# Moving four pieces of VectorE's work in a gated cross-attention and mixture-of-experts layer

## The chip, the cores and the metric

The kernel runs on one core of one Trainium2 chip. The metric is device time in microseconds, from launch to the last store, as the median of several runs. Engines are named as in the profile: TensorE (PE, with PEld for its weight loads), VectorE (DVE), ScalarE (ACT), GpSimd (POOL) and SyncE (SP). Each engine works its own list of instructions in order; between engines, order is kept by semaphores on which an instruction's engine waits.

## The reference

One layer in float32, over 16 sequences of 128 tokens with 256 features:

```python
x = x + tanh(g_xattn) * attention(layernorm(x), ctx, ctx)   # 16 heads of 16, context of 128 rows
x = x + tanh(g_ffn)   * experts(layernorm(x))               # on the new x
# experts(h): logits = h @ Wg (16 experts); the best 2, softmax over these two
#   sum over the chosen e of gate_e * ((silu(h @ W1[e] + b1[e]) * (h @ W11[e] + b11[e])) @ W2[e] + b2[e])
#   + a shared expert of the same form, hidden width 1024, for every token
```

Both layer norms have no learned scale. The choice of the two experts is exact, so the router's logits are float32 products.

## The kernel before

A sequence is one tile of 128 tokens; two tiles make a pair, and there are eight pairs (`PAIRS`, the last is `LAST` = 7). Attention goes pair by pair. A pair has four slots (`UNITS`, u = 0 to 3), one for each of its two tiles times the two halves of its heads. Behind attention come the first half of the shared expert with the router's tables (positions of every token in a list sorted by expert), then the experts in 47 blocks of 128 sorted rows, then the second half of the shared expert and the sum.

The order of the work is written out by hand. Each engine has a function `pair(j, ...)` (PE line 479, ACT 732, DVE 948, POOL 1276) that says what it does in each slot of pair j. The slots of pair j carry work of its neighbours too: the keys, queries, values and first score products of pair j+1, the first layer norm of pair j+2, and the output projection, second layer norm and router of pair j-1. The middle pairs run in loops (`Fori`): VectorE's and TensorE's loops hold two pairs a turn, ScalarE's and GpSimd's one.

What one pair does, with the names and lines used below:

- **Scores.** GpSimd spreads the keys block by block (`spread_keys`, 1241), TensorE multiplies (`scores`, 431) into the PSUM tile `big`, VectorE takes row maxima (`row_max`, 878), ScalarE makes eight exponentials with their sums (`exps`, 709), VectorE inverts the sums (`row_inv`, 886), GpSimd scales (`normalise`, 1255).
- **Values.** TensorE transposes the probabilities into `mid` (`transpose_probs`, 442), ScalarE copies them out (`copy_probs`, 719), TensorE multiplies with the values (`weigh_values`, 454), ScalarE copies the heads out (`copy_heads`, 725).
- **The bank `work`.** One PSUM bank serves, one after another, project_out(j-1, 0), project_k(j+1), project_out(j-1, 1), project_q(j+1), project_v(j+1), transpose_xf(j-1), project_xnT(j+2) and router(j-1) (lines 402, 417, 461, 468, 396, 475). TensorE may write the next only when the one before has been copied out, and waits for that on semaphores. In slot 3, `project_xnT(j + 2)` waits for `xfT_ready`, and `router(j - 1)` for `xnT_ready`; in the next pair's slot 0, project_out waits for `lg_taken` (the logits copied) and project_k for `o_taken` (the add of project_out to x).
- **First layer norm, two pairs ahead.** VectorE takes mean and variance of a tile (`ln1_stats`, which calls `norm_var`, 843 to 846), GpSimd raises the variance to the power -1/2 (`rstd1`, 1225), VectorE applies both (`ln1_apply`, 855); TensorE transposes (`project_xnT`), VectorE copies (`copy_xnT`, 892).
- **Second layer norm and router, a pair behind.** VectorE adds project_out to x and takes the statistics (`add_attention`, 862 and `norm_var`), GpSimd makes the power (`rstd2`, 1231), VectorE applies (`ln2_apply`, 872), TensorE transposes into `work` (`transpose_xf`, 468), VectorE copies that to `xfT` (`copy_xfT`, 924); TensorE makes the logits (`router`, 475), VectorE copies them (`choose_copy`, 928) and finds the two best experts of each token (`choose`, 934 to 946). GpSimd splits `xfT` into a high and a low part for later (`keep_xfT`, 1261 and 1264).
- **Weights' split.** In pairs 2 to 5 GpSimd also splits a weight matrix for the shared expert, one piece of 128 columns a slot (`split`, 1270 and 1272), and in pair 7 another in larger pieces.

VectorE's dependent steps are chained through the semaphore `dve_step` (`link`, 830); in a loop the count it waits for is an offset to a base that the loop's turn sets (`base`).

Of the kernel before, what the change touches and what calls it, by code (L numbers as in the profile page):

```python
# [21 lines left out]
P = 128  # L22
# [4 lines left out]
ALU = mybir.AluOpType  # L27
# [54 lines left out]
def flamingo_layer(nc, x, ctx_t, attn_w, col_bias, bo, g_xattn, g_ffn, w_gate, up_w, down_w, expert_bias,  # L82
                   bs2, consts, out):
    es = ExitStack()
    with es:
# [613 lines left out]
        def _(act):  # L699
# [22 lines left out]
            def copy_heads(j, u):  # L722
# [3 lines left out]
                    .then_inc(heads_copied, 1)  # L726

            def load_context(j):
                act.wait_ge(v_ps, j)
                act.dma_start(ctxT, ctx_t[j]).then_inc(ctx_loaded, 16)  # L730

            def pair(j, ahead, ahead2):
                for u in range(UNITS):
                    copy_probs(j, u)
                    if u < 2:
                        exps(j, u + 2)
                    elif ahead:
                        exps(j + 1, u - 2)
                    copy_heads(j, u)
                    if u == 2 and ahead2:  # L740
                        load_context(j + 2)
# [4 lines left out]
            exps(0, 1)  # L746
            pair(0, True, True)
            with act.Fori(1, LAST - 1) as j:
                pair(j, True, True)
            pair(LAST - 1, True, False)  # L750
            pair(LAST, False, False)

# [9 lines left out]
            for s in range(4):  # L762
                for c in range(HC):
                    shared_silu(s, c)
            act.wait_ge(gate_exp_in, 1)
# [59 lines left out]
        def _(dve):  # L825
            v = nc.vector
            links = [0, 0]
            base = [0]

            def link(ins):  # L830

                links[0] += 1
                ins.then_inc(dve_step, 1)
                dve.wait_ge(dve_step, base[0] + links[0])

# [15 lines left out]
            def ln1_apply(j, b):  # L851
                dve.wait_ge(ln1_rstd, 2 * j + b + 1)
                if not (isinstance(j, int) and j < 1):
                    dve.wait_ge(xnT_ps, j)
                v.tensor_scalar(xn[:, b, :], x_all[:, 2 * j + b, :], mv1[:, b, 0:1], rs1[:, b:b + 1],
                                ALU.subtract, ALU.mult).then_inc(xn_ready, 1)
# [61 lines left out]

            def copy_xfT(j):
                dve.wait_ge(xfT_ps, j + 1)  # L920
                if not (isinstance(j, int) and j < 1):
                    dve.wait_ge(lg_ps, j)
                    dve.wait_ge(xfT_kept, j)
                v.tensor_copy(xfT[:, :, :].rearrange("p c n -> p (c n)"), work[:, :]).then_inc(xfT_ready, 1)

            def choose_copy(j):
# [20 lines left out]

            def pair(j, slot, ahead, behind, ahead2):
                for u in range(UNITS):
                    if u < 2:  # L950
                        row_max(j, u + 2)
                    elif ahead:
                        row_max(j + 1, u - 2)
                    if u < UNITS - 1:
                        row_inv(j, u + 1)
                    elif ahead:
                        row_inv(j + 1, 0)

                    if behind and u < 2:
                        add_attention(j - 1, u)  # L960
                    if ahead2 and u < 2:
                        ln1_stats(j + 2, u)
                    if ahead and u < 2:
                        (copy_k, copy_q)[u](j + 1)
                    if behind and u < 2:
                        ln2_apply(j - 1, u)
                    if ahead and u == 2:
                        copy_v(j + 1, 1 - slot)
                    if ahead2 and u == 2:
                        for b in range(2):  # L970
                            ln1_apply(j + 2, b)
                    if behind and u == 2:
                        copy_xfT(j - 1)
                    if ahead2 and u == 3:
                        copy_xnT(j + 2)
                    if behind and u == 3:
                        choose_copy(j - 1)
                        choose(j - 1)

# [24 lines left out]
            dve.wait_ge(tanh_ready, 1)  # L1004
            pair(0, 0, True, False, True)
            pair(1, 1, True, True, True)

            before = links[0]
            LINKS = 2 * (2 * 2 + 2 * 2 + 4)
            with dve.Fori(1, LAST // 2) as i:  # L1010
                base[0] = (i - 1) * LINKS
                for q in range(2):
                    pair(2 * i + q, q, True, True, True)
            assert links[0] - before == LINKS, links[0] - before
            base[0] = (LAST // 2 - 2) * LINKS
            pair(LAST - 1, 0, True, True, False)
            pair(LAST, 1, False, True, False)
            def copy_rows(b, p):
# [37 lines left out]
            for b in range(2):  # L1056
                add_attention(LAST, b)
                ln2_apply(LAST, b)
                shared_hidden(0, [b])
            copy_xfT(LAST)  # L1060
            shared_hidden(0, [2])
# [156 lines left out]
        def _(pool):  # L1218
            g = nc.gpsimd

            def rstd1(j, b):
                pool.wait_ge(ln1_var, 2 * j + b + 1)
                if not (isinstance(j, int) and j < 1):
                    pool.wait_ge(xn_ready, 2 * j)
                g.tensor_tensor(rs1[:, b:b + 1], ve1[:, b:b + 1], mhalf[:, :], ALU.pow).then_inc(ln1_rstd, 1)

# [49 lines left out]
            def pair(j, ahead, behind, ahead2, split_first=None):  # L1276
                for u in range(UNITS):
                    if u == 0:
                        spread_keys(j, UNITS - 1)
                    elif ahead:  # L1280
                        spread_keys(j + 1, u - 1)
                    if u < UNITS - 1:
                        normalise(j, u + 1)
                    elif ahead:
                        normalise(j + 1, 0)
                    if behind and u < 2:
                        rstd2(j - 1, u)
                    if ahead2 and u == 1:
                        for b in range(2):
                            rstd1(j + 2, b)  # L1290
                    if u == 2:
                        bias_x(j)
                    if behind and u == 3:
                        keep_xfT(j - 1)
                    if split_first == 0:
                        pool.wait_ge(raw_first_loaded, 16)
                        split(UNITS * (j - 2) + u, raw_first, 0, UNITS * (j - 2) + u, PIECES)
                    if split_first == 1:
                        pool.wait_ge(raw_odd, 16)
                        split(PIECES + u, raw_first, 1, u, UNITS)  # L1300

            pool.wait_ge(half_ready, 1)
            g.memset(dring[:, :, :], 0.0).then_inc(xs_zero, 1)
            for b in range(2):
                rstd1(0, b)
            for b in range(2):
                rstd1(1, b)
            pool.wait_ge(const_loaded, 16)
# [115 lines left out]
```

## Time and profile before

| what | value |
|---|---|
| median of 3 runs | 617.28 us (616.94 to 618.81) |
| the profiled execution | 617.98 us, span 616.2 us |
| PE busy | 562.4 us, 91% of the span |
| PE weight loads busy | 445.0 us, 72% |
| DVE busy | 402.3 us, 65% |
| ACT busy | 213.9 us, 35% |
| POOL busy | 361.5 us, 59% |
| mean granted TensorE clock | 0.980 |

The shares are means over stages that differ. Attention takes the first 197 us or so, the shared expert's first half and the tables go on to about 227 us, the experts follow. A matmul's end is modelled, so a busy TensorE says where it had work, not that it was at its peak; the idle time ahead of an instruction, and what ended it, is the more useful column. In the chain that ended last, TensorE has 75% of the span, VectorE 13%, GpSimd 4% and ScalarE 2%.

### The profile page before, as it was taken

How to read it: one execution, taken by the hardware profiler on the slowest of the kernel's cores; microseconds unless marked ns; L12 is line 12 of the kernel's file. 1: busy time of each engine (PE TensorE's matmuls, PEld its weight loads, DVE VectorE, ACT ScalarE, POOL GpSimd, SP SyncE). 2: the span in 40 equal slices, each digit the busy share in tenths (PEclk: the TensorE clock that was granted, in tenths of full speed). 3: DMA queues.
4: the chain of work that ended last, by engine and by line, in shares of the span. 5: the costliest groups of instructions: out<-in, count | busy, mean ns of one | idle time of the engine just before them, and what ended most of it. 6: DMA issues, size and time to landing. Idle time of an engine off the chain costs nothing.

```text
span 616.2 us, 11682 instructions
## 1 busy us (share of the span) xinstructions
PE 562.4 (91%) x3146; PEld 445.0 (72%) x3147; DVE 402.3 (65%) x861; ACT 213.9 (35%) x740; POOL 361.5 (59%) x264
## 2 busy tenths in 40 slices
PE   5789889889887899968999899999999999989997
PEld 4356656656656678856888677888888888868786
DVE  5467777777655583375777878777787765323763
ACT  0677776776786111111222112222222222111110
POOL 4477798898879317780556965585585500057700
PEclk9799999999998999997999999999999999989999
DMA  7562000000020602241455695557558210123303
GB/s 247 234 252 79 28 27 18 26 26 23 20 78 18 236 20 104 103 161 42 157 196 198 208 310 197 196 196 270 198 172 288 85 43 27 36 69 105 102 26 118
DMA packets 32320, 76.05 MB, mean 123 GB/s; under 512 B 4896, under 2 KB 21408, under 8 KB 29344
## 3 DMA queue, kind: packets, MB, share of 16 engines
q1 hardware_dynamic: 12944, 51.52, 23.3%
q10 hardware_dynamic: 16272, 15.74, 8.1%
q0 software_dynamic: 3072, 8.39, 4.3%
q8 instruction: 17, 0.28, 0.2%
q14 instruction: 15, 0.12, 0.1%
HBM read 54.93 MB, written 18.61 MB: 119 GB/s over the span
## 4 chain that ended last, share of the span: by engine, by line
PE 75%; DVE 13%; issue 6%; POOL 4%; ACT 2%; DVEq 1%; ACTq 0%; POOLq 0%
PE mid L646 13%; PE big L627 7%; PE big L629 7%; PE big L628 7%; PE work L402 5%; PE big L549 4%; PE big L551 4%; PE big L550 4%; PE last L567 4%; PE work L567 4%; PE mid L637 3%; PE big L431 3%; PE work L417 2%; PE mid L442 2%; PE work L611 2%
## 5 line engine op out<-in xcount | busy, mean ns | idle before, releaser
L1270 POOL TENSOR_TENSOR u_hi<-arena,const 128x2048 fp32r<-128x2048 f32 x16 | 57.6, 3601 | 88.0 <-PE big L629 74.9
L772 ACT ACTIVATE arena<-arena 128x512 f32<-128x512 f32 x47 | 29.6, 630 | 199.7 <-DVE arena L1147 199.7
L709 ACT ACTIVATE arena<-big,nmax 128x128 f32<-128x128 f32 x256 | 90.3, 397 | 5.2 <-DVE nmax L878 5.0
L646 PE MATMUL mid<-dring,arena 128*128 x376 | 89.1, 380 | 0.8 <-issue 0.8
L627 PE MATMUL big<-u_hi,xsT_hi 128*128 x188 | 82.6, 440 | 1.7 <-issue 1.7
L1272 POOL TENSOR_TENSOR u_lo<-arena,u_hi 128x2048 fp32r<-128x2048 f32 x16 | 77.5, 4843 | 1.3
L1255 POOL TENSOR_TENSOR arena<-arena,rinv 128x1024 f32<-128x1024 f32 x32 | 60.7, 1896 | 24.6 <-DVE rinv L886 24.1
L629 PE MATMUL big<-u_hi,xsT_lo 128*128 x188 | 74.5, 396 | 0.0
L628 PE MATMUL big<-u_lo,xsT_hi 128*128 x188 | 74.2, 395 | 0.0
L646 PEld LDWEIGHTS mid<-dring,arena 128*128 128x128 f32 x376 | 67.8, 190 | 8.6 <-issue 1.2
L1155 DVE TENSOR_TENSOR arena<-arena 128x512 f32<-128x512 f32 x47 | 73.2, 1557 | 0.2
L1147 DVE TENSOR_TENSOR arena<-big,bring 128x512 f32<-128x512 f32 x47 | 32.5, 691 | 61.7 <-PE big L629 61.7
L709 ACT ACTIVATION_READ_ACCUMULATOR arena<-big,nmax 128x1 f32 x256 | 60.8, 237 | 0.0
L759 ACT ACTIVATE arena<-big,bias 128x512 f32<-128x512 f32 x32 | 21.9, 687 | 106.4 <-PE big L551 99.7
L549 PE MATMUL big<-xfT_hi,u_hi 128*128 128x512 f32 x128 | 52.7, 412 | 4.1 <-DVE arena L1033 4.1
L1033 DVE SCALAR_TENSOR_TENSOR arena<-big,bias,arena 128x512 f32<-128x512 f32 x32 | 23.8, 750 | 43.5 <-ACT arena L759 42.7
L878 DVE TENSOR_REDUCE nmax<-big 128x8 f32<-128x1024 f32 x32 | 39.0, 1222 | 17.9 <-PE big L431 16.6
L551 PE MATMUL big<-xfT_hi,u_lo 128*128 128x512 f32 x128 | 50.5, 394 | 0.0
L550 PE MATMUL big<-xfT_lo,u_hi 128*128 128x512 f32 x128 | 50.4, 393 | 0.0
L719 ACT ACTIVATE arena<-mid 128x512 f32<-128x512 f32 x64 | 35.0, 597 | 41.2 <-PE mid L442 40.6
L1361 POOL DMA_INDIRECT xf_all<-sorted_y,pos x16 | 15.2, 951 | 56.1 <-DMA sorted_y<-arena 51.6
L1337 POOL DMA_INDIRECT sorted_x<-xf_all,pos x32 | 31.1, 973 | 26.9 <-DVE pos L1119 17.4
(133 smaller groups left out, 1105.5 us busy)
## 6 DMA issues: line engine op xcount, KB each, us to landing
arena<-up_w_dram SPq DMA_DIRECT2D x16, 1024.0 KB, 7.6
bring<-expert_bias_dram SPq DMA_DIRECT2D x16, 640.0 KB, 5.2
dring<-down_w_dram SPq DMA_DIRECT2D x18, 512.0 KB, 3.3
sorted_y<-arena ACTq DMA_DIRECT2D x47, 128.0 KB, 1.8
arena<-sorted_x ACTq DMA_DIRECT2D x43, 128.0 KB, 2.3
sorted_x<-dring SPq DMA_DIRECT2D x3, 1536.0 KB, 8.4
dring<-up_w_dram SPq DMA_DIRECT2D x2, 1024.0 KB, 4.9
xf_all<-xfs SPq DMA_DIRECT2D x16, 128.0 KB, 2.0
```

The source lines that it names most:

```text
L549: mm(big[:, c % 2, w, :], w_hi, x_hi[k], start=(k == 0), stop=False)
L550: mm(big[:, c % 2, w, :], w_hi, x_lo[k], start=False, stop=False)
L551: i = mm(big[:, c % 2, w, :], w_lo, x_hi[k], start=False, stop=(k == DC - 1))
L627: mm(big[:, p, w, :], x_hi, u_hi[:, slot, o:o + HID], start=(k == 0), stop=False)
L628: mm(big[:, p, w, :], x_hi, u_lo[:, slot, o:o + HID], start=False, stop=False)
L629: i = mm(big[:, p, w, :], x_lo, u_hi[:, slot, o:o + HID], start=False, stop=(k == DC - 1))
L646: i = mm(mid[:, 1, 0:D], gT[:, p, c, :], dring[:, slot, c * D:(c + 1) * D], start=(c == 0), stop=(c == HC - 1))
L709: i = nc.scalar.activation(probs[:, u % 2, h, :], big[:, u % 2, h // 4, (h % 4) * CTX:(h % 4 + 1) * CTX], ACT.Exp, bias=nmax[:, u % 2, h:h ...
L1155: v.tensor_tensor(gg[:, p, :], sl[:, p, :], hb11[:, p, :], ALU.mult).then_inc(g_ready, 1)
L1255: g.tensor_tensor(probs[:, u % 2, :, :], probs[:, u % 2, :, :], rinv[:, u % 2, :].unsqueeze(2).to_broadcast([P, HG, CTX]), ALU.mult).then_ ...
L1270: g.tensor_tensor(u_hi[:, slot, n], source[:, n], ones, ALU.mult).then_inc(hi_done, 1)
L1272: ins = g.tensor_tensor(u_lo[:, slot, n], source[:, n], u_hi[:, slot, n], ALU.subtract)
```

## The change

- `copy_xfT` moves from VectorE to ScalarE. In a pair it stands in slot 2 behind `copy_heads`; for the last pair it stands behind two of the shared expert's SiLUs.
- `choose` of pair j-1 moves from slot 3 of pair j to slot 2 of pair j+1, behind `copy_v`; `choose_copy` stays. In the last pair the one left over is done in slot 3 as before.
- `ln1_stats` of both tiles moves from slots 0 and 1 of pair j (for j+2) to slot 3 of the pair before; `ln1_apply` moves from slot 2 to slots 0 and 1, one tile in each, behind `copy_k` and `copy_q`.
- `rstd1` makes both tiles' powers in one instruction, in slot 0 in place of two in slot 1.
- VectorE's loop over the middle pairs is written out, since its pairs now differ at the ends.

TensorE's list is unchanged. The diff, cut a little:

```diff
@@ ScalarE
+            def copy_xfT(j):
+                act.wait_ge(xfT_ps, j + 1)
+                if not (isinstance(j, int) and j < 1):
+                    act.wait_ge(lg_ps, j)
+                    act.wait_ge(xfT_kept, j)
+                nc.scalar.activation(xfT[:, :, :].rearrange("p c n -> p (c n)"), work[:, :], ACT.Copy).then_inc(xfT_ready, 1)
...
-            def pair(j, ahead, ahead2):
+            def pair(j, ahead, ahead2, behind):
                 for u in range(UNITS):
                     copy_probs(j, u)
...
                     copy_heads(j, u)
+                    if u == 2 and behind:
+                        copy_xfT(j - 1)
                     if u == 2 and ahead2:
                         load_context(j + 2)
...
             for s in range(4):
                 for c in range(HC):
+                    if s == 0 and c == 2:
+                        copy_xfT(LAST)
                     shared_silu(s, c)
@@ VectorE
             def ln1_apply(j, b):
-                dve.wait_ge(ln1_rstd, 2 * j + b + 1)
+                dve.wait_ge(ln1_rstd, j + 1)
...
-            def pair(j, slot, ahead, behind, ahead2):
+            def pair(j, slot, ahead, behind, ahead2, behind2, ahead3):
...
                     if behind and u < 2:
                         add_attention(j - 1, u)
-                    if ahead2 and u < 2:
-                        ln1_stats(j + 2, u)
                     if ahead and u < 2:
                         (copy_k, copy_q)[u](j + 1)
+                    if ahead2 and u < 2:
+                        ln1_apply(j + 2, u)
                     if behind and u < 2:
                         ln2_apply(j - 1, u)
                     if ahead and u == 2:
                         copy_v(j + 1, 1 - slot)
-                    if ahead2 and u == 2:
-                        for b in range(2):
-                            ln1_apply(j + 2, b)
-                    if behind and u == 2:
-                        copy_xfT(j - 1)
+                    if behind2 and u == 2:
+                        choose(j - 2)
                     if ahead2 and u == 3:
                         copy_xnT(j + 2)
                     if behind and u == 3:
                         choose_copy(j - 1)
-                        choose(j - 1)
+                        if not ahead:
+                            choose(j - 1)
+                    if ahead3 and u == 3:
+                        for b in range(2):
+                            ln1_stats(j + 3, b)
...
+            for b in range(2):
+                ln1_stats(2, b)
-            with dve.Fori(1, LAST // 2) as i:
-                base[0] = (i - 1) * LINKS
-                for q in range(2):
-                    pair(2 * i + q, q, True, True, True)
+            for j in range(2, PAIRS):
+                pair(j, j % 2, j < LAST, True, j + 2 < PAIRS, True, j + 3 < PAIRS)
@@ GpSimd
-            def rstd1(j, b):
-                pool.wait_ge(ln1_var, 2 * j + b + 1)
+            def rstd1(j):
+                pool.wait_ge(ln1_var, 2 * j + 2)
...
-                g.tensor_tensor(rs1[:, b:b + 1], ve1[:, b:b + 1], mhalf[:, :], ALU.pow).then_inc(ln1_rstd, 1)
+                g.tensor_tensor(rs1[:, :], ve1[:, :], mhalf[:, :].to_broadcast([P, 2]), ALU.pow).then_inc(ln1_rstd, 1)
...
-                    if ahead2 and u == 1:
-                        for b in range(2):
-                            rstd1(j + 2, b)
+                    if ahead2 and u == 0:
+                        rstd1(j + 2)
```

## Rows read from the trace of the kernel before

**Rows 1.** Stretches: us, busy PE, PEld, DVE, ACT, POOL (instructions), clock, DMA, GB/s.

```profile
124.18:146.91 22.73, 20.51 (x160) 13.87 (x161) 17.58 (x54) 16.68 (x79) 20.50 (x25) 1.00 0.08 23
...
sum 114.05, PE 102.53 PEld 69.41 DVE 86.69 ACT 83.54 POOL 99.45; mean PE 20.51 PEld 13.88 DVE 17.34 ACT 16.71 POOL 19.89
```

**Rows 2.** Waits in 55.39:169.44: who waited for whom, us, times, longest.

```profile
PE work L402 <- DVE x_all L862: 5.4, 5, 1.4
...
PE work L475 <- DVE arena L892: 1.5, 5, 0.4
...
PE work L396 <- DVE xfT L924: 1.1, 4, 0.3
```

**Rows 3.** Chain that ended last, in order of time: start us, us, what.

```profile
130.02 0.68 DVE xfT L924
...
135.28 1.16 DVE chosen L944
```

**Rows 4.** TensorE's timeline, one stretch: start us, us, operation, [idle before it <-releaser].

```profile
124.18 1.13 PE L431 MATMUL big<-arena 64*128 64x512 f32 x4 [0.58 <-DVE arena L907]
...
129.42 1.13 PE L431 MATMUL big<-arena 64*128 64x512 f32 x4
...
130.83 0.65 PE L396 MATMUL work<-const,arena 128*128 128x128 f32 x4 [0.28 <-DVE xfT L924]
...
132.64 1.16 PE L475 MATMUL work<-wg_pad,xfT 128*128 128x128 f32 x8 [0.29 <-DVE arena L892]
...
138.36 1.99 PE L402 MATMUL work<-arena 128*128 128x256 f32 x8 [1.00 <-DVE x_all L862]
...
146.91 1.13 PE L431 MATMUL big<-arena 64*128 64x512 f32 x4 [0.57 <-DVE arena L907]
```

**Rows 5.** ScalarE's timeline, slot 2; last, line 719: ns min/median/max, first and last start.

```profile
127.71 1.08 ACT L719 ACTIVATE arena<-mid 128x512 f32<-128x512 f32 x2 [2.78 <-PE mid L442]
...
131.43 0.43 ACT L725 ACTIVATE arena<-last,bias 128x128 f32<-128x128 f32 x1
...
L719 ACT ACTIVATE arena<-mid x64: 591/597/667, 25.5 to 195.4; 128x512 f32<-128x512 f32 x64
```

**Rows 6.** VectorE's timeline, pairs 1 and 5; last, line 855: ns min/median/max.

```profile
50.64 1.23 DVE L878 TENSOR_REDUCE nmax<-big 128x8 f32<-128x1024 f32 x1 [0.45 <-PE big L431]
...
127.97 2.12 DVE L855 TENSOR_SCALAR arena<-x_all,mv,rs 128x256 f32 x2
...
133.83 0.19 DVE L928 COPY logits<-work 128x32 f32<-128x32 f32 x1 [1.25 <-PE work L475]
...
136.54 1.23 DVE L878 TENSOR_REDUCE nmax<-big 128x8 f32<-128x1024 f32 x1
...
139.08 0.43 DVE L843 BATCH_NORM_STATS2 stats<-x_all 128x6 f32 x1
...
139.77 0.15 DVE L846 TENSOR_SCALAR ve<-mv 128x1 f32<-128x1 f32 x1
...
141.28 0.46 DVE L872 TENSOR_SCALAR xfs<-x_all,mv,rs 128x256 f32 x1
...
142.03 1.22 DVE L878 TENSOR_REDUCE nmax<-big 128x8 f32<-128x1024 f32 x1 [0.30 <-PE big L431]
...
L855 DVE TENSOR_SCALAR arena<-x_all,mv,rs x16: 403/887/1364, 5.7 to 151.5; 128x256 f32<-128x256 f32 x8, 128x256 f32 x8
```

**Rows 7.** GpSimd's timeline, pairs 1 and 5.

```profile
49.96 1.14 POOL L1241 TENSOR_TENSOR arena<-arena,head_mask 128x512 f32<-128x512 f32 x1 [0.91 <-DVE arena L899]
...
123.08 1.22 POOL L1225 TENSOR_TENSOR rs<-ve,mhalf 128x1 f32<-128x1 f32 x2
...
128.62 1.32 POOL L1250 TENSOR_TENSOR x_all<-x_all,arena 128x512 f32 x1
...
141.13 0.45 POOL L1272 TENSOR_TENSOR u_lo<-dring,u_hi 128x128 fp32r<-128x128 f32 x1
```

**Rows 8.** Chain that ended last, behind the last stretch.

```profile
177.41 1.90 POOL arena L1255
```

More of the change, by code:

```diff
@@ L746, in _ @@
             exps(0, 1)
-            pair(0, True, True)
+            pair(0, True, True, False)
             with act.Fori(1, LAST - 1) as j:
-                pair(j, True, True)
-            pair(LAST - 1, True, False)
-            pair(LAST, False, False)
+                pair(j, True, True, True)
+            pair(LAST - 1, True, False, True)
+            pair(LAST, False, False, True)
             def shared_silu(s, c):
@@ L826, in _ @@
             v = nc.vector
-            links = [0, 0]
-            base = [0]
+            links = [0]
             def link(ins):
@@ L833, in link @@
                 ins.then_inc(dve_step, 1)
-                dve.wait_ge(dve_step, base[0] + links[0])
+                dve.wait_ge(dve_step, links[0])
             def carry():
@@ L917, in copy_v @@
                               bank[:, :].rearrange("p (s a c) -> p s a c", a=2, c=DH)).then_inc(v_copied, 1)
[L919 to L924, printed above, removed]
             def choose_copy(j):
@@ L1004, in _ @@
             dve.wait_ge(tanh_ready, 1)
[L1005 to L1009, printed above, removed]
-            with dve.Fori(1, LAST // 2) as i:
-                base[0] = (i - 1) * LINKS
-                for q in range(2):
-                    pair(2 * i + q, q, True, True, True)
[L1014 to L1017, printed above, removed]
+            for b in range(2):
+                ln1_stats(2, b)
+            pair(0, 0, True, False, True, False, True)
+            pair(1, 1, True, True, True, False, True)
+            for j in range(2, PAIRS):
+                pair(j, j % 2, j < LAST, True, j + 2 < PAIRS, True, j + 3 < PAIRS)
             def copy_rows(b, p):
@@ L1059, in _ @@
                 shared_hidden(0, [b])
-            copy_xfT(LAST)
             shared_hidden(0, [2])
@@ L1303, in _ @@
             g.memset(dring[:, :, :], 0.0).then_inc(xs_zero, 1)
[L1304 to L1307, printed above, removed]
+            rstd1(0)
+            rstd1(1)
             pool.wait_ge(const_loaded, 16)
```

## The prediction

> **What bounds the kernel now.** I read the busy times by stretch first, then the waits, the chain that ended last, and the order of work of one pair on each engine. The change touches the attention stage and its tail only. The stretches to look at are those from one pair's first score product for its successor (scores(j+1, 0), the mark S below) to the next pair's: five such stretches, for j = 1 to 5, are 114.05 us together, and in a typical one of 22.73 us TensorE is busy 20.51, GpSimd 20.50 and VectorE 17.58 [rows 1]. So TensorE is nearest the limit and waits a little; the question is where. The waits say it: in the five stretches it waits 5.4 us ahead of project_k for o_taken (the add of project_out, VectorE), 1.5 ahead of the router for copy_xnT, and 1.1 ahead of project_xnT for copy_xfT [rows 2]. The chain goes the same way: copy_xfT, then choose, whose last step took 1.16 us [rows 3]. In one stretch: S at 124.18, project_xnT at 130.83, router at 132.64, project_k at 138.36, S again at 146.91 [rows 4]. From S to 130.83 and from 138.36 to 146.91 TensorE's own order rules; between these, VectorE's list does.
>
> **The copy of the second norm's transposes, now ScalarE's.** TensorE's list is not changed: in slot 3 project_xnT(j+2) still waits for xfT_ready, since both use the bank `work`. On VectorE the copy ended at 130.02 + 0.68 = 130.70, and TensorE went on 0.13 later [rows 3, 4]. ScalarE works its list in order, and the copy now stands behind copy_probs(j, 2), the eight exponentials of exps(j+1, 0) and copy_heads(j, 2). These begin at 127.71, when the transposes of slot 2 arrive, which is fixed from S by TensorE; the exponentials end where copy_heads starts, at 131.43, and copy_heads ends at 131.43 + 0.43 = 131.86 [rows 5]. A copy of 128x512 out of PSUM on ScalarE is in the trace: 0.60 us [rows 5]. So the copy ends at 132.46, and with the same 0.13 project_xnT starts at 132.59 in place of 130.83: 1.76 us late, in each of five pairs (1 to 5; pair 0 has no copy, pairs 6 and 7 no project_xnT). That adds 8.8 us. From below, two copies take 1.08 us, so the second costs 0.48: five times 0.12 less, 0.6. From above nothing more: its other waits, lg_ps and xfT_kept, are a pair old.
>
> What it gives back: everything behind project_xnT is late as well, so VectorE has caught up. The waits ahead of the router (1.5 in all) and of project_k (5.4 in all) go [rows 2]. 8.8 - 6.9 = **+1.9 us**. The wait of 0.28 ahead of project_xnT is inside the 1.76. What is left is TensorE's own work and one chain through ScalarE, so nothing that leaves VectorE elsewhere can give back more. In pair 6 the router waits for the copy instead, about a microsecond, but from there to the end of attention GpSimd's list leads (it starts at normalise(7, 0), 177.41, which needs only VectorE's maxima and the exponentials, both ahead of that copy) [rows 8]: 0. The last copy stands between two SiLUs and finds ScalarE idle: 0.
>
> **Statistics a slot sooner.** ln1_stats(j+3) now stands in slot 3 behind choose_copy. The logits' copy starts at 133.83, 1.19 behind the router's start, and takes 0.19; one tile's statistics take from 139.08 to 139.77 + 0.15, 0.84 us; two end 3.06 behind the router. Then comes the row maximum, and in the trace project_k followed the start of that maximum by 138.36 - 136.54 = 1.82 [rows 4, 6]. So project_k can start 4.88 behind the router; TensorE alone needs 138.36 - 132.64 - 1.00 (one of the five waits) = 4.72. A wait of 0.16 comes back in four pairs (j + 3 exists up to j = 4): **+0.6 us**, between 0 and that.
>
> **ln1_apply in slots 0 and 1.** It leaves slot 2, where two took 2.12 us [rows 6]; that was slack for row_max and copy_xnT and is counted above. In slot 0 it stands between copy_k and ln2_apply. There ln2_apply started at 141.28 and the next row maximum at 142.03, after 0.30 us of idling [rows 6]. One more such operation takes 0.40 us at least, but its range goes to 1.36 [rows 6]: the slow ones lie beside long GpSimd operations (127.97 to 130.09, with a bias_x from 128.62 [rows 7]), so the two engines seem to lock each other out. The row maximum leads to add_attention(j, 1), for which project_q waits with no room. If all goes freely the maximum is 0.05 to 0.1 late; if the second of the two operations is held by spread_keys, which copy_k itself releases and which takes 1.04 to 1.14, it is 0.95 late. In pairs 2 to 5 GpSimd mostly does short pieces of the split at that time (0.45 us at 141.13 [rows 7]), beside which ln2_apply took 0.46, hardly more than free. I take 0.25, near that row: **+1.0 us** for four pairs (0 to 3.8). In pair 1 there are no pieces: spread_keys ran from 49.96 to 51.10, right at ln2_apply's time [rows 7], so ln2_apply would end at about 51.45 where the row maximum started at 50.64 [rows 6]: **+0.8 us** (0 to 0.9).
>
> The Trainium skill, page "SBUF — State Buffer", section "SBUF: two separate sides", says that VectorE and GpSimd share a pair of ports as an exclusive lock: whichever starts first holds it for a whole instruction and the other is fully blocked. By that rule alone the second operation loses to spread_keys in every pair, which is the second rival below; the 0.46 beside a split piece shows that it need not meet a long holder.
>
> **choose a pair later, one power for two tiles, VectorE's loop written out.** choose(j-2) takes the room that ln1_apply leaves behind copy_v; it has until the next score product ends, and no engine waits for it: 0. It was the largest piece ahead of project_k, but that wait is counted as gone already. The power: two took 1.22 us, and one of twice the width costs between half and all of that [rows 7]; GpSimd idles 2 us in a stretch of 22.73, so it saves 0 on the path, and it now stands in slot 0, where ln1_apply needs it: a risk inside the 0.95. The loop's turn on VectorE made one of the five waits at project_k 1.4 us long; it is in the 5.4.
>
> **Sum.** 1.9 + 0.6 + 1.0 + 0.8 = +4.3 us. The profiled execution took 617.98 us (span 616.2 and 1.8 around it), 0.70 over the median of 617.28; from itself it goes to 622.3, from the median to **621.6 us**. Behind attention all waits for its last tile, so the shift passes on unchanged. Ends: 1.3 with the cheap copy and nothing from the ports or the statistics, 7.2 with every term at its top.
>
> **Rivals.**
> 1. *Only the fixed part shows.* ScalarE's late copy and the waits it swallows nearly cancel, and the statistics and ports cost nothing: +1.3 to +1.9, 618.9 us, which is no change. For it: ln2_apply hardly suffers in the loop. Against: two more VectorE steps stand where 0.30 us was free. 25%.
> 2. *The ports.* ln2_apply loses to spread_keys in every pair: 1.9 + 0.6 + 3.8 + 0.8 = +7.1, 624.4 us. For it: the 2.12 us of two ln1_applies beside GpSimd. Against: the short pieces. 14%.
> 3. *Faster.* VectorE was the limit, and its list loses copy_xfT, choose and ln1_apply between S and project_k. If TensorE then waits nowhere, 5.4 + 1.5 + 1.1 = 8.0 us go: 609.3 us. GpSimd would allow it. It decides at the end of scores(j+1, 1), 129.42 + 1.06 = 130.48 [rows 4]: if xfT is copied by then, this rival holds. Against it stands ScalarE's order, by which the copy begins 1.4 us behind that point. 9%.
>
> **Numbers.** The forecast holds with 52%, on its own from 620 to 623.5 us. What a measurement here can tell from no change is about 0.3%, 1.85 us. Slower: 52 + 14 + 2 of the first rival, 68%. Same: 23 of the first rival and 1 of the third, 24%. Faster: 8%. The range from 618.0 to 624.8 leaves out the third rival, the lowest of the first and the top of the second, about 18%.
>
> **What would show it.** In the profile after, TensorE waits some 2 us ahead of project_xnT in pairs 1 to 5, released by ScalarE's write of xfT, which starts right behind copy_heads; the waits ahead of the router and most of those ahead of project_k are gone; S to S is 23.2 to 23.7 us; VectorE has more idle time and the chain goes through the exponentials. ln1_apply or ln2_apply at 1 us or more in slot 0 would show the ports. I am wrong if xfT_ready comes ahead of the exponentials' end, if TensorE does not wait there, or if the stretches fall under 22 us.

## The result: 0.6% slower, and the profile after

The changed kernel takes 621.01 us (median of 20 executions, 619.38 to 623.51) against 617.38 for the kernel before on the same chips (20 executions): a ratio of 1.0058, with a 95% interval of 1.0040 to 1.0076, or +3.6 us. Its profiled execution took 619.98 us (span 618.2), that of before 617.98 (616.2).

The page's busy times and the first line of its chain, of the changed kernel:

```profile
PE 561.7 (91%) x3146; PEld 445.3 (72%) x3147; DVE 394.8 (64%) x853; ACT 216.5 (35%) x748; POOL 358.5 (58%) x256
...
PE 77%; DVE 8%; issue 5%; POOL 5%; ACT 4%; ACTq 0%; DVEq 0%; POOLq 0%
```

VectorE is 7.5 us less busy, and its share of the chain has fallen from 13% to 8%; ScalarE's has risen from 2% to 4%. VectorE was relieved, and the kernel is not faster.

The five stretches that [rows 1] sum up, in the changed kernel (columns as there):

```profile
55.57:78.48 22.91, 20.33 (x161) 13.91 (x161) 13.77 (x43) 16.69 (x78) 17.61 (x19) 1.00 0.07 24
...
101.39:124.37 22.98, 20.39 (x160) 13.88 (x161) 16.59 (x53) 17.02 (x80) 20.20 (x23) 1.00 0.08 23
124.37:148.77 24.40, 21.82 (x161) 15.50 (x161) 16.57 (x54) 17.13 (x80) 20.22 (x23) 0.93 0.08 22
...
sum 115.90, PE 103.13 PEld 71.04 DVE 78.12 ACT 84.61 POOL 96.98; mean PE 20.63 PEld 14.21 DVE 15.62 ACT 16.92 POOL 19.40
```

The sum went from 114.05 to 115.90. But one stretch is 1.5 us longer than the others and has a granted clock of 0.93; without that, the five are only 0.4 us longer than before. The waits in the same stretches, as in [rows 2], with every row of PE that has a microsecond or more (PE's matmuls, not its weight loads):

```profile
PE work L396 <- ACT xfT L733: 9.4, 5, 1.9
...
PE big L431 <- DVE arena L917: 2.3, 4, 0.6
```

The waits for VectorE ahead of the router and of project_k are gone, and project_xnT waits 1.9 us for ScalarE in each of five pairs: 9.4 us in place of 5.4 + 1.5 + 1.1 = 8.0. The timelines of ScalarE and of TensorE in the last of the stretches, which answer [rows 4, 5]:

```profile
156.00 0.42 ACT L725 ACTIVATE arena<-last,bias 128x128 f32<-128x128 f32 x1
156.25 0.66 ACT L733 ACTIVATE xfT<-work 128x512 f32<-128x512 f32 x1
```

```profile
154.00 1.13 PE L431 MATMUL big<-arena 64*128 64x512 f32 x4
157.04 0.65 PE L396 MATMUL work<-const,arena 128*128 128x128 f32 x4 [1.91 <-ACT xfT L733]
...
158.48 1.16 PE L475 MATMUL work<-wg_pad,xfT 128*128 128x128 f32 x8
...
163.05 1.99 PE L402 MATMUL work<-arena 128*128 128x256 f32 x8
```

The copy starts right behind copy_heads, ends at 156.91, and project_xnT follows 0.13 later. From there to the end of the stretch at 171.47 no matmul waits for VectorE; what is left of such waits is the second row above, 0.6 us ahead of S in the four other stretches, as in the kernel before.

Finer windows around the long stretch, same columns, show where its 1.5 us are:

```profile
130.00:132.00 2.00, 0.74 (x4) 0.00 (x0) 1.64 (x4) 2.00 (x13) 1.83 (x4) 1.00 0.32 34
132.00:134.00 2.00, 1.35 (x7) 1.36 (x8) 0.44 (x3) 0.52 (x2) 1.79 (x2) 0.68 0.25 97
134.00:136.00 2.00, 2.00 (x11) 2.00 (x10) 0.44 (x1) 1.14 (x3) 1.83 (x3) 0.50 0.00 0
136.00:138.00 2.00, 2.00 (x26) 1.20 (x24) 1.17 (x8) 2.00 (x13) 1.83 (x4) 0.96 0.00 0
```

TensorE is idle for most of 130 to 132, in the wait for ScalarE; then its granted clock is at 0.50, the 1.2 GHz level, until about 136. No fall of this kind lies in the five stretches of before.

### The profile page after: what moved, and what is told of

It reads as the page before. It is cut to its first block, busy times and chain, and to the rows that moved or that the text cites. A ratio compares the mean times of both kernels' runs of the same rounds, so it can differ in the third digit from the quotient of the medians.

```text
span 618.2 us, 11561 instructions
## 1 busy us (share of the span) xinstructions
PE 561.7 (91%) x3146; PEld 445.3 (72%) x3147; DVE 394.8 (64%) x853; ACT 216.5 (35%) x748; POOL 358.5 (58%) x256
## 4 chain that ended last, share of the span: by engine, by line
PE 77%; DVE 8%; issue 5%; POOL 5%; ACT 4%; ACTq 0%; DVEq 0%; POOLq 0%
PE mid L646 13%; PE big L627 7%; PE big L629 7%; PE big L628 7%; PE work L402 5%; PE big L549 4%; PE big L551 4%; PE big L550 4%; PE last L567 4%; PE work L567 4%; PE big L431 3%; PE mid L442 3%; PE mid L637 3%; ACT arena L709 2%; PE work L417 2%
## 5 line engine op out<-in xcount | busy, mean ns | idle before, releaser
L768 ACT ACTIVATE arena<-big,bias 128x512 f32<-128x512 f32 x32 | 21.9, 687 | 103.6 <-PE big L551 96.9
```

## The experiments

Two theories stood after the result. **A**: the time goes where the prediction put it, into ScalarE's late copy, and the rest of the change is nearly neutral. **B**: something else in the change (the first norm's new places, the written-out loop, GpSimd's order) carries the loss or hides a gain. One table for all runs; each kernel's ratio is to the kernel before on the same chip. "Six" is the time from the first instruction of project_v in pair 0 to that in pair 6, six stretches, in the profiled execution; "wait" is TensorE's longest for a copy or an add in the last five of them; "falls" are those of the granted clock to 0.50; "clock" is the mean granted clock over all of a kernel's executions that have one on record (for before, 84 of them on four chips).

| kernel | median us | ratio [95%] | six | falls of the clock in them | wait | clock |
|---|---|---|---|---|---|---|
| before | 617.38 | 1 | 134.8 | 0 | 1.4 | 0.983 |
| before, run again | 617.62 | 1.0001 [0.9984, 1.0019] | 134.8 | 0 | 1.4 | |
| changed kernel | 621.01 | 1.0058 [1.0040, 1.0076] | 137.2 | 1 | 1.9 | 0.978 |
| changed kernel, profiled again | 619.65 | one execution | 137.3 | 1 | 1.9 | |
| copy_back_on_vector | 619.47 | 1.0060 [1.0039, 1.0082] | 135.4 | 0 | 1.3 | 0.981 |
| copy_alone_on_scalar | 621.88 | 1.0090 [1.0071, 1.0109] | 141.5 | 2 | 1.9 | 0.978 |
| copy_and_statistics_replaced | 623.38 | 1.0119 [1.0090, 1.0148] | 141.5 | 1 | 2.6 | 0.981 |
| loop_written_out | 613.59 | 0.9952 [0.9934, 0.9970] | 131.4 | 0 | 0.9 | 0.984 |
| written_out_copy_on_scalar | 621.91 | 1.0069 [1.0037, 1.0101] | 138.3 | 1 | 1.9 | 0.978 |
| written_out_first_norm | 621.73 | 1.0071 [1.0043, 1.0098] | 139.0 | 1 | 2.4 | 0.978 |
| compare_delayed | 617.01 | 0.9995 [0.9973, 1.0016] | 133.8 | 0 | 1.0 | 0.983 |
| written_out_half_queries | 610.95 | 0.9896 [0.9859, 0.9933] | 128.7 | 0 | 0.9 | 0.984 |
| wait_filled | 623.96 | 1.0129 [1.0104, 1.0154] | 141.5 | 0 | 0.6 | 0.984 |
| wait_filled_four | 625.08 | 1.0133 [1.0111, 1.0154] | 141.4 | 0 | 0.6 | 0.983 |

From the first project_v of pair 6 to the end of the span all profiles need 443.9 to 447.4 us, before and changed kernel 445.7 both: the change acts within attention.

**Control and second profile.** The kernel before was run once more as a control, and the changed kernel profiled once more.

> The kernel before once more, unchanged, for the place of its clock falls and as a control. In the profiles so far attention is only about 1 us longer in the changed kernel where TensorE runs at its full clock, but the times differ by 3.6. Theory (the rest is TensorE's clock, which falls to its lower level in stretches of a few us, at other places in other executions, and costs time only where TensorE has work): this execution shows falls at other places than the first one, fewer of them where TensorE is busy, and its time lies 1 to 3 us under 618. Rival (the falls stand at the same places in every execution of a kernel): the same falls and the same 618 us.

> The changed kernel once more, unchanged, for a second look at its clock falls. Theory: stretches S to S of 22.9 us wherever no fall lies in them, one or more falls in attention or the experts at other places than in the first look; 619.5 to 623.5 us. Rival (something in attention itself differs between executions): a stretch of over 23.3 us without a fall.

The control is at 1.0001. The second profile of the changed kernel has the same stretches within 0.1 us and the same fall of the clock at the same place, so the trace above is no accident of one execution. Both expectations of falls at other places missed: the control's falls start within 0.4 us of those of the first profile, only the one at 189 us, behind the six stretches, is missing, and its time is 618.4 us, not 1 to 3 us under 618.

**The copy back on VectorE**, all else as changed:

```diff
 # VectorE's pair(), slot 2
                     if behind2 and u == 2:
                         choose(j - 2)
+                    if behind and u == 2:
+                        copy_xfT(j - 1)
 # ScalarE's pair()
-                    if u == 2 and behind:
-                        copy_xfT(j - 1)
```

> The changed kernel with one part undone: the copy of xfT is VectorE's again, in slot 2 behind choose. Theory (ScalarE's copy, behind the eight exponentials, makes TensorE wait 1.9 us ahead of project_xnT): the wait shrinks to some 0.3 to 0.6 us, a stretch from S to S goes from 22.9 to about 22.3 us, and the time to 616 to 617 us, under the kernel before. Rival 1 (the moved statistics and ln1_apply cost the time, by the ports): the wait goes but the time stays at 620 to 621. Rival 2 (the added time is TensorE's clock falling at another place, whoever copies): stretches shorter, but the time stays within 1 us of 621.

A miss: 619.5, slower than before. The wait for ScalarE is gone, and VectorE's own list is late at two other places. Its timeline in one stretch:

```profile
128.74 1.25 DVE L942 CAST idxf<-idx 128x4 f32<-128x4 uint32 x1
130.03 0.38 DVE L943 TENSOR_TENSOR chosen<-const,idxf 128x64 f32<-128x64 f32 x1
130.44 0.69 DVE L923 COPY xfT<-work 128x512 f32<-128x512 f32 x1
...
141.82 0.48 DVE L854 TENSOR_SCALAR arena<-x_all,mv,rs 128x256 f32<-128x256 f32 x1 [1.28 <-POOL rs L1221]
```

A cast of 128x4 takes 1.25 us beside GpSimd's bias_x, and the copy starts at 130.44 behind it (bias_x is GpSimd's add of a bias to x); project_xnT waits 0.65 us for it. Then ln1_apply waits 1.28 us for the one power, which lies behind a normalise on GpSimd; the row maximum and the add to x come behind it, and project_q waits 1.29 us for that add. So the rest of the change is not neutral: theory A as it stood falls. (The six stretches are only 0.6 us longer than before, the median 3.7 us by the ratio; the difference is not explained.)

**Only the copy, loop kept:** before, with the copy_xfT lines of the diff alone.

> The kernel before with one part done: only the copy of xfT is ScalarE's. Theory: project_xnT is 1.76 us late, and choose still stands between the router and project_k, which therefore gives nothing back; a stretch takes about 24.2 us, the five together 7 us more, the time 624 us: more than the whole change. Rival (the copy's place does not matter, or VectorE's freed time pays for it): 617 to 619 us.

The time is some 2 us below what was expected, the mechanism as expected: three stretches without a fall take 23.1 to 23.9, project_xnT waits 9.4 us for ScalarE, and the waits for o_taken are not swallowed wholly (2.9 of 5.4 us are left). The copy alone costs more than the whole change.

**Another order of VectorE's list:** copy back on VectorE, choose in slot 0, statistics in slot 2, copy_xnT ahead of row_max.

```diff
 # VectorE's pair()
+                        if ahead2 and u == 3:
+                            copy_xnT(j + 2)
                         # row_max
...
                         add_attention(j - 1, u)
+                    if behind2 and u == 0:
+                        choose(j - 2)
...
-                    if behind2 and u == 2:
-                        choose(j - 2)
+                    if ahead3 and u == 2:
+                        for b in range(2):
+                            ln1_stats(j + 3, b)
+                    if behind and u == 2:
+                        copy_xfT(j - 1)
```

> A version of the changed kernel after the theory: the copy of xfT is VectorE's in slot 2, with both ln1_stats ahead of it where VectorE waits for the transposes; copy_xnT stands ahead of the row maximum in slot 3; choose stands in slot 0 between add_attention and copy_k, where VectorE waits for project_k. Theory: TensorE's waits ahead of project_xnT, the router and project_k go almost wholly, a stretch takes 21.1 to 21.7 us, the time 609 to 613 us. Rival 1 (the ports: choose and ln1_apply are held by GpSimd in slot 0 and make copy_k and project_q late): 22.3 us or more a stretch, 615 to 618 us. Rival 2 (GpSimd, busy 20.2 of 22.9 us, becomes the bound): some 22 us, with GpSimd hardly idle.

A miss of over 10 us. choose ends at 144.16 in slot 0 (its compare held for 0.95), copy_k comes late by that, and the power that ln1_apply needs later still, so that TensorE waits up to 2.6 us ahead of project_q. VectorE's timeline:

```profile
143.21 0.95 DVE L943 TENSOR_TENSOR chosen<-const,idxf 128x64 f32<-128x64 f32 x1
144.21 0.88 DVE L898 TENSOR_SCALAR arena<-work,bias 128x256 f32<-128x256 f32 x2
147.14 0.48 DVE L854 TENSOR_SCALAR arena<-x_all,mv,rs 128x256 f32<-128x256 f32 x1 [2.05 <-POOL rs L1221]
```

This theory, that the list needs only a better order, went no further. What was left to test was each part by itself.

**Only the loop written out:**

```diff
-            with dve.Fori(1, LAST // 2) as i:
-                base[0] = (i - 1) * LINKS
-                for q in range(2):
-                    pair(2 * i + q, q, True, True, True)
+            for j in range(2, LAST - 1):
+                pair(j, j % 2, True, True, True)
```

> The kernel before with one part done: VectorE's loop over the middle pairs is written out, nothing moved. Theory: the loop's turn (0.46 us) goes, waits against constants are 0.1 us shorter at a few places: 615.5 to 617, same or slightly faster than before. Rival (the longer program costs VectorE time in fetching): 618 us or more, with VectorE idle for no released wait.

More than expected: 0.9952, 3.0 us faster than before, and of the parts run by themselves it is the only one that gains. A turn of the loop costs 0.46 us (23.2 against 22.7 in the stretch that holds it); the six stretches lose 3.4. Where the rest comes from, first in VectorE's timeline (before, then written out):

```profile
111.78 0.16 DVE L943 CAST idxf<-idx 128x4 f32<-128x4 uint32 x1
112.08 1.15 DVE L944 TENSOR_TENSOR chosen<-const,idxf 128x64 f32 x1
113.80 1.23 DVE L878 TENSOR_REDUCE nmax<-big 128x8 f32<-128x1024 f32 x1 [0.57 <-DVE chosen L944]
```

```profile
111.98 0.23 DVE L944 TENSOR_TENSOR chosen<-const,idxf 128x64 f32<-128x64 f32 x1
112.44 1.22 DVE L878 TENSOR_REDUCE nmax<-big 128x8 f32<-128x1024 f32 x1 [0.23 <-PE big L431]
```

and then in GpSimd's (before, then written out):

```profile
111.89 1.27 POOL L1264 TENSOR_TENSOR xfT_lo<-xfT,xfT_hi 128x512 f32 x1 [0.17 <-POOL xfT_hi L1261]
```

```profile
112.02 1.32 POOL L1260 TENSOR_TENSOR xfT_lo<-xfT,xfT_hi 128x512 f32 x1 [0.17 <-POOL xfT_hi L1257]
```

In the loop, choose's compare comes 0.19 us behind GpSimd's subtract and lasts to that one's end, 1.15 us; written out it comes 0.04 us ahead of the subtract and takes 0.23. The row maximum stands behind it, and the add that project_k waits for behind that: three stretches take 21.9 us in place of 22.7, 23.2 and 22.7, the middle one with the turn in it. In the other two of the five the compare still starts 0.05 us behind the subtract (at 67.50 and 155.71), lasts 1.30, and project_k still waits 0.9 and 0.8 us; where the compare is short that wait is gone.

**That compare 0.2 us later:** the written-out loop with two linked memsets of one column ahead of it.

```diff
+                for _ in range(2):
+                    link(v.memset(carrier[:, :], 0.0))
                 link(v.tensor_tensor(chosen[...],
```

> The kernel before with the loop written out, and two tiny memsets of one column, each waited for, ahead of choose's last step, the compare with two inputs: some 0.2 us of VectorE's time a pair. Theory (written out, the compare starts 0.04 us ahead of GpSimd's subtract of xfT and takes 0.23 us; in the loop it started 0.2 us behind it and was held to the subtract's end, 1.15 us): the compare is held again, takes 0.9 to 1.2 us, project_k waits about 1 us more, a stretch goes back to 22.7 us and the time to 616.5 to 618 us. Rival (the loop itself, its registers and its turn, was the cost): the compare stays short, 0.2 us a pair more, 614.5 us.

As expected: 0.9995, no gain left that can be told from none, 22.7 us a stretch; of the 3.4 us of the six stretches 2.4 are gone, and what stays is about the loop's turn and small waits. The compare's durations in the profile (ns, lowest, median, highest):

```profile
L946 DVE TENSOR_TENSOR chosen<-const,idxf x8: 224/1046/1136, 66.0 to 212.9; 128x64 f32<-128x64 f32 x8
```

0.2 us of work costs 0.8 us a stretch, since the compare now starts behind the subtract. That is the rule the prediction weighed for ln1_apply, of the Trainium skill, "SBUF — State Buffer", section "SBUF: two separate sides": the ports that VectorE and GpSimd share go to whichever starts first, for a whole instruction, and the rule is for those VectorE instructions that run in a two-port mode or have two inputs in SBUF. The trace agrees here, with 0.23 against 1.15 us for one instruction, the compare, which has two inputs.

**Written out, and only the copy on ScalarE:** the two edits together.

> The kernel before with VectorE's loop written out and, of the moves, only the copy of xfT on ScalarE. Theory (the written-out loop gains some 3.3 us, and the copy behind the exponentials loses more than that): project_xnT is 1.6 to 1.8 us late, the router's and project_k's waits have little left to give back (0.2 and 0.1 us), so a stretch goes from 21.9 to 22.9 to 23.3 us and the time from 613.6 to 619 to 621 us: the copy alone explains the changed kernel's time. Rival (the first norm's and choose's moves make the changed kernel slow, the copy is covered): 614 to 616 us.

The mechanism is as expected, and four stretches without a fall take 22.8 to 23.7 us; the time, 621.9, is 0.9 above the range and about the changed kernel's, with its wait row to the digit (`L396 <- ACT xfT`, 9.4 us, five times, 1.9 longest). Against the written-out loop the copy by itself costs 7.2 us by the two ratios (1.0069 and 0.9952): 4.9 in the stretches, 1.9 in the one with a fall of the clock behind a wait, and the rest not seen in the profile.

**Written out, and only the first norm's parts** (choose and copy_xfT stay where before has them; the loop is written out as above):

```diff
-                    if ahead2 and u < 2:
-                        ln1_stats(j + 2, u)
+                    if ahead2 and u < 2:
+                        ln1_apply(j + 2, u)
-                    if ahead2 and u == 2:
-                        for b in range(2):
-                            ln1_apply(j + 2, b)
                         choose(j - 1)
+                    if ahead3 and u == 3:
+                        for b in range(2):
+                            ln1_stats(j + 3, b)
 # and rstd1 for both tiles in slot 0
```

> The kernel before with the loop written out and, of the moves, only the first norm's: statistics in slot 3, ln1_apply in slots 0 and 1, one power for two tiles; the copy of xfT and choose stay where they were. Theory: the statistics now stand with choose ahead of the row maximum that leads to project_k and cost their 1.6 us there in four stretches, less 0.3 that ln1_apply gives back in slot 2: 22.9 to 23.2 us a stretch, 618 to 620 us. Rival 1 (VectorE has room for them): 613 to 615 us. Rival 2 (ln1_apply waits for the power behind normalise in slot 0, as in the kernel with the copy back on VectorE): an idle VectorE ahead of ln1_apply of 1 us or more, and project_k or project_q later by it.

Three stretches are as expected (23.0), the median is 1.7 us above the range. What its second rival names, a wait for the power, is not there: ln1_apply follows copy_k at once (145.21). TensorE's timeline and waits show that the statistics now stand ahead of the row maximum on which project_k's add depends:

```profile
142.38 1.99 PE L402 MATMUL work<-arena 128*128 128x256 f32 x8 [1.34 <-DVE x_all L861]
```

```profile
PE work L402 <- DVE x_all L861: 7.6, 6, 2.4
```

So each of the two moved parts, alone, brings the faster loop back to about 23 us a stretch, through different waits, and together, with choose moved as well, they are no worse than one. That settles A against B: the late copy is enough for the changed kernel's time, as A has it, and the rest of the change holds one gain and one more loss, as B has it. The copy is enough for that time, but not needed for it: with it undone the ratio is the same (1.0060), through other waits. The move of choose was not run by itself.

**The wait filled.** Is it the wait for ScalarE that brings the fall of the clock? TensorE does products ahead of project_xnT that nothing reads:

```diff
                     if ahead2 and u == 3:
+                        if behind:
+                            for _ in range(7):
+                                mm(mid[:, 1, 0:256], ident, xnT[:, 0, :], start=True, stop=True)
                         pe.wait_ge(xfT_ready, j) if behind else pe.wait_ge(v_copied, j + 2)
```

> The changed kernel with seven products of 128 columns by 256 added on TensorE, in slot 3 of each middle pair ahead of the wait for xfT, into a bank that is free then and whose content nobody reads: the 1.9 us of waiting become work, nothing else moves. Theory (3 of the 3.6 us are TensorE's clock falling to its lower level inside attention, brought on by the waits of 1.9 us): stretches stay at 22.9 us, no clock fall between 55 and 171 us in the profile, the time drops to 618 to 619. Rival (the fall comes whether TensorE waits or not, or the 3.6 us lie elsewhere): 621 us or more.

> The changed kernel, and ahead of project_xnT in slot 3 TensorE does four float32 products (eight matmul instructions, by the run before 0.235 us each, 1.88 us together) into a spare part of PSUM that nothing reads. They fill the wait of 1.9 us for ScalarE's copy of xfT, and should not lengthen it. Theory (the fall of TensorE's granted clock follows the 1.9 us wait, and falls of this kind make up what the median of the changed kernel has over its profiled execution): every stretch of pairs 2 to 6 is 22.9 to 23.1 us, no slice between 34 and 170 us has a clock under 0.9, the sum from the second project_v to the last in attention is some 1.5 us under the 137.2 of the changed kernel, and the median is 618.5 to 619.8, 1.002 to 1.004 of the kernel before. Rival (the falls inside attention are not what lifts the median): stretches as said, but 620.3 to 621.5. If the wait stays beside the products, the stretches are over 23.3 and the run tells nothing.

The second of these was meant to hold four products. The kernel that ran still held seven, so it is a repeat of the first and does not test what its expectation says; four were not run. Both overfill the wait, since a product is two matmul instructions of 0.235 us:

```profile
133.32 3.29 PE L498 MATMUL mid<-arena,const 128*128 128x256 f32 x14
136.45 0.60 PE L396 MATMUL work<-const,arena 128*128 128x128 f32 x4
```

A stretch takes 24.1 us, and the times (1.0129, 1.0133) say nothing on what the falls are worth. But the wait is gone in both, and with it the fall: none lies in the six stretches, and the mean clock over 11 executions is 0.983 again, against 0.978 over the changed kernel's 22. In the other profiles each of the seven falls in the six stretches starts within 0.9 us of the end of a TensorE wait of 1.9 us or more. That the wait brings the fall fits all of this; since the added products also lengthen the stretch, it is not shown apart from that.

**A faster version.** On the written-out loop, copy_q tells TensorE of each half of the queries as it is written, and the first scores wait for the first half only:

```diff
-                if u == 0:
-                    pe.wait_ge(qT_ready, j + 1)
+                if u < 2:
+                    pe.wait_ge(qT_ready, 2 * j + 1 + u)
 # copy_q: then_inc(qT_ready, 1) on both halves
```

> The kernel before with the loop written out, and one thing that no part of the change touches: copy_q tells TensorE of each half of the queries by itself, so the next pair's first score product waits for the first half only. Theory (the 0.58 us ahead of scores(j+1, 0) are on the path in every stretch of every kernel here): 0.4 us less in seven pairs, 610.5 to 611.5 us. Rival 1 (the next wait, VectorE's chain to project_k or GpSimd, takes it back): 613 to 613.6 us. Rival 2 (shifting the phase makes VectorE and GpSimd hold each other at another place): 615 us or more, with a compare or ln2_apply of about 1 us.

610.95, as expected, 0.9896 [0.9859, 0.9933]: it beats both kernels. The wait of 0.58 us ahead of S is gone, and three stretches take 21.4 us in place of 21.9.

## Why the prediction came near, and where its steps missed

The time of 621.0 lies by the forecast of 621.6, the sign is right, and the named mechanism is there. The sum behind it is not the one that came out.

1. **The copy on ScalarE.** Forecast: project_xnT 1.76 us late in five pairs, 8.8, less 6.9 that the waits ahead of the router and project_k give back. Measured: a wait of 1.9 in four and of 1.7 in one, 9.4 less the 1.1 of before = 8.3 us late, and those waits gone. TensorE's waits rose by 9.4 - 8.0 = 1.4 us, against 1.9; the stretches without the fall by only 0.4. The step holds in kind and is 0.5 to 1.5 us too large. The forecast of 23.2 to 23.7 us from S to S missed: 22.9 undisturbed.
2. **Statistics in slot 3, +0.6.** Nothing: project_k does not wait in the changed kernel, 163.05 - 158.48 = 4.57 us behind the router, less than the 4.72 that was taken for TensorE alone. The step failed in the changed kernel. In written_out_first_norm, where choose also stands ahead of the row maximum and no late copy gives VectorE time, project_k waits 1.25 to 1.34 us in three of the stretches.
3. **Ports in slot 0, +1.0.** Nothing there for TensorE. In slot 0 of pairs 2 to 5 ln2_apply takes 0.66, 0.40, 0.40 and 0.57 us, and no wait follows; the held one is in slot 1. VectorE's timeline of pair 3:

```profile
95.79 0.48 DVE L865 TENSOR_SCALAR arena<-x_all,mv,rs 128x256 f32<-128x256 f32 x1
96.19 0.40 DVE L882 TENSOR_SCALAR xfs<-x_all,mv,rs 128x256 f32<-128x256 f32 x1
96.51 1.22 DVE L888 TENSOR_REDUCE nmax<-big 128x8 f32<-128x1024 f32 x1
...
101.39 1.13 DVE L882 TENSOR_SCALAR xfs<-x_all,mv,rs 128x256 f32<-128x256 f32 x1
```

   In slot 1 ln2_apply takes 1.13 us beside a spread_keys that starts at 101.28, and no TensorE wait follows from it. The second rival had such a hold in slot 0 of every pair; the hold is there, but in pairs 2 to 5 a slot later.
4. **Pair 1, +0.8.** 21.29 against 20.78 us between the first two project_v: +0.5. The mechanism is the forecast one: spread_keys starts at 49.63, ln2_apply, at 49.79, takes 1.13 us in place of 0.40, and project_q, which did not wait before, waits 0.36.
5. **The loop.** It was costed at one turn inside the 5.4 us. Alone it is worth 3.4 us of the six stretches, 2.4 of them by the compare that slips ahead of GpSimd. In the changed kernel the late copy swallows the same waits, so the sum was not hurt by this. But the prediction read the 1.16 us of choose's last step in the chain and did not ask why a compare of 128x64 lasts that long; that it was held by GpSimd, and could start ahead of it, is what a better change could have used.
6. **Not foreseen: the clock.** 1.5 us in the profile, behind one of the five waits for ScalarE.

Together, within attention: 0.4 + 0.5 undisturbed and 1.5 by the clock, 2.4 us, where 4.3 was forecast and 3.6 is the difference of the medians. Without the clock the first rival, "only the fixed part", would have been nearer than the forecast. So the total was met partly by luck, through a term that was not in the sum. The 1.2 us between 2.4 and 3.6 stay open: the profiled execution of before (617.98) lies above its median and that of the changed kernel (619.98) below its own, and the stretches of executions without a profile are not known. The mean clock (0.978 against 0.983) suggests more falls in those; but executions of the two kernels with the same mean clock of 0.986, on several chips, still differ by about 4 us (medians 619.6, of four, and 615.2, of 20), so that is not shown either.

Against the third rival the deciding point was the end of scores(j+1, 1): the copy would have had to be done by then. It began 156.25 - 154.00 - 1.06 = 1.2 us behind it, where the prediction had 1.4.

## What to carry to other kernels

Before moving an operation to an engine that is idle on average, find what stands ahead of it in that engine's list at that point: here ScalarE is busy 35% of the span, and TensorE still waited 1.9 us for the copy behind eight exponentials. Read the short steps of VectorE beside GpSimd's timeline by their start times: the compare, the cast and the norm's apply, started just behind a long GpSimd instruction, lasted to its end here, so a few hundredths of a microsecond decided 0.8 us. Not every step is held: in the changed kernel the statistics at 145.61 take their usual 0.42 us beside a normalise that started at 145.30. And run the parts of a change one by one: here the plainest, writing out a loop, was 3 us faster, and the others took it back.

## What the runs showed of the hardware that was not expected

- One instruction, a compare of 128x64 on VectorE, takes 0.23 us when it starts 0.04 us ahead of a GpSimd subtract and 1.15 us when it starts 0.19 behind; two memsets of some 0.2 us put ahead of it cost 0.8 us a stretch. A cast of 128x4 took 1.25 us in place of 0.16 when it started 0.05 us behind GpSimd's bias_x of 1.28 us.
- In the six stretches, TensorE's granted clock fell to 0.50 only in kernels whose longest wait there is 1.9 us or more (the changed kernel, copy_alone_on_scalar, copy_and_statistics_replaced, written_out_copy_on_scalar, written_out_first_norm: one or two falls each), and in none of the kernels with waits of 1.4 us or less. Not each such wait brings a fall: in the changed kernel one of five did, the same one in both profiles. With the waits filled by products no fall was seen in them. Outside the six stretches the clock falls in kernels of both kinds, as at 189 us in the kernel before, at the end of attention.
- A copy of 128x512 from PSUM takes 0.66 us on ScalarE and 0.69 on VectorE: the move gained nothing in the operation itself.
